# A decoder layer on 8 cores: the causal rows of the second query tile of self attention are added by VectorE instead of TensorE

**Profiler page.** One profiled execution on the slowest core, in us unless ns is written; L12 is line 12 of the kernel. 1 busy time (PEld: TensorE's weight loads), 2 busy tenths in 40 slices (PEclk: granted clock), 3 DMA queues, 4 the chain that ended last, 5 costly groups with the idle time before them and its releaser, 6 DMA issues.

```text
span 109.3 us, 2534 instructions; the slowest of 8 cores (108.5 to 109.3 us)
## 1 busy us (share of the span) xinstructions
PE 98.6 (90%) x883; PEld 75.7 (69%) x883; DVE 75.3 (69%) x255; ACT 70.0 (64%) x181; POOL 43.4 (40%) x61
## 2 busy tenths in 40 slices
PE   5999999999999698999779997989999797996891
PEld 2336757778788598999679975758678554763590
DVE  0915889865864279996774265897888497898731
ACT  5016999395868899849701137797698998991210
POOL 7150969999999999997000000000000000000000
PEclk9999999999999999999999999999999999999999
DMA  3899999999950000000000000000000000000001
GB/s 76 157 239 309 319 337 303 335 332 316 345 217 7 0 6 0 0 0 0 6 0 0 0 0 0 0 6 0 3 6 0 3 0 0 6 0 0 0 0 48
DMA packets 3180, 9.23 MB, mean 84 GB/s; under 512 B 352, under 2 KB 1632, under 8 KB 3168
## 3 DMA queue, kind: packets, MB, share of 16 engines
q1 hardware_dynamic: 3168, 9.08, 26.9%
HBM read 8.94 MB, written 0.13 MB: 83 GB/s over the span
## 4 chain that ended last, share of the span: by engine, by line
PE 65%; ACT 19%; DVE 10%; issue 3%; ACTq 0%; DVEq 0%
PE bank L346 10%; PE bank L968 8%; PE bank L973 8%; PE bank L183 8%; PE bank L464 7%; PE bank L432 6%; PE bank L375 4%; ACT ctx_kan_u L511 4%; PE bank L1017 3%; ACT ctx_kan_u L517 3%; ACT exps L335 2%; ACT probs L356 2%; PE bank L387 2%; PE bank L422 1%; ACT bank L529 1%
## 5 line engine op out<-in xcount | busy, mean ns | idle before, releaser
L749 POOL TENSOR_TENSOR spl<-spl,scaler 128x384 f32<-128x384 f32 x24 | 23.5, 1009 | 3.5 <-DMA spl<-in_spline 3.5
L346 PE MATMUL bank<-consts,exps 128*128 128x128 f32 x112 | 16.3, 278 | 1.1 <-ACT exps L335 0.8
L335 ACT ACTIVATE exps<-bank,cross_row_max 128x256 f32<-128x256 f32 x32 | 13.4, 482 | 5.1 <-DVE cross_row_max L475 5.0
L346 PEld LDWEIGHTS bank<-consts,exps 128*128 128x128 f32 x112 | 12.4, 141 | 4.6 <-ACT exps L335 3.2
L475 DVE CUSTOM_DVE_ANT_0 bank<-bank,mask_q 128x256 f32<-128x256 f32 x32 | 12.6, 455 | 3.1 <-PE bank L464 3.1
L360 DVE COPY probs<-bank 128x512 f32<-128x512 f32 x15 | 10.3, 689 | 5.8 <-PE bank L346 4.9
L335 ACT ACTIVATE exps<-bank,self_row_max 128x128 f32<-128x128 f32 (+1 forms) x32 | 11.1, 450 | 1.9 <-DVE self_row_max L442 1.9
L183 PE MATMUL bank<-idle_in 128*128 128x512 bf16 x26 | 9.0, 511 | 1.2 <-DVE idle_in L1172 1.2
L356 ACT ACTIVATE probs<-bank 128x512 f32<-128x512 f32 x13 | 7.8, 599 | 2.7 <-PE bank L346 2.6
L968 PE MATMUL bank<-x_kan_planes,spl 128*128 128x128 f32 x64 | 8.0, 278 | 1.4 <-DVE x_kan_planes L561 1.4
L464 PE MATMUL bank<-cross_k,cross_qz 32*128 32x256 f32 x64 | 9.1, 400 | 0.0
(11 more groups left out here) (137 smaller groups left out, 193.6 us busy)
## 6 DMA issues: line engine op xcount, KB each, us to landing
spl<-in_spline SPq DMA_DIRECT2D x6, 768.0 KB, 13.1
out_w<-in_out_w SPq DMA_DIRECT2D x1, 640.0 KB, 21.3
scaler<-in_scaler SPq DMA_DIRECT2D x3, 192.0 KB, 7.7
base<-in_base SPq DMA_DIRECT2D x1, 576.0 KB, 15.6
rope_c<-in_rope SPq DMA_DIRECT2D x1, 576.0 KB, 19.7
ffn_i<-in_ffn SPq DMA_DIRECT2D x1, 576.0 KB, 21.4
uniform<-in_uniform SPq DMA_DIRECT2D x1, 256.0 KB, 8.0
mask_q<-in_mask_q SPq DMA_DIRECT2D x1, 256.0 KB, 19.8
```

Of the source, the lines that this page charges most:

```text
L335: last = nc.scalar.activation(exps[u % len(exps)][:, g * w:(g + 1) * w], bank[:, g * w:(g + 1) * w], ACT.Exp, bias=self.row_max[t][:, h:h ...
L346: last = nc.tensor.transpose(banks[self.turn_bank[u]][:, b * P:(b + 1) * P], exps[u % len(exps)][:, b * P:(b + 1) * P], ident)
L749: nc.gpsimd.tensor_tensor(dst, kan_w(r, c), scaler[:, r], ALU.mult).then_inc(done, 1)
```

**Old kernel.**

- time, median of 3 runs: 111.22 us (111.13 to 111.35)
- the profiled execution's own time: 111.13 us
- its span on the slowest core: 109.3 us (all cores 108.5 to 109.3)
- TensorE matmul busy: 98.6 us (90%)
- VectorE busy: 75.3 us (69%)
- ScalarE busy: 70.0 us (64%)
- GpSimd busy: 43.4 us (40%)
- granted TensorE clock: 1.0 on all cores (0.999 on one)

**Task.**

```python
def _L0_attn_ref(x, qk_w, qk_b, v_w, cproj_w, resid_gain, skip_gain, centre_gain):
    ...
    scores = jnp.einsum('bhqd,bhkd->bhqk', q, k) / jnp.sqrt(jnp.float32(hd))
    causal = jnp.tril(jnp.ones((s, s), dtype=bool))
    neg = jnp.finfo(scores.dtype).min
    scores = jnp.where(causal, scores, neg)
    attn = jax.nn.softmax(scores, axis=-1)
    ...
    new_attn = resid_gain * attn + skip_gain * eye[None, None] - centre_gain * uniform[None, None]
    out = jnp.einsum('bhqk,bhkd->bhqd', new_attn, v)
    ...
x = x + _L0_attn_ref(_layernorm(x, axis=-1), ...)
x = x + _L0_xattn_ref(_layernorm(x, axis=-1), ctx_1024, ctx_1024, mask_SxS2_ff0, ...)
x = x + _L0_ffn_ref(_layernorm(x, axis=-1), ...)
```

**Patch.** For the second tile the bf16 products are left out, and the first score product of each bank starts the accumulation. VectorE's one reduction for each unit becomes two fused operations, one for each head: each adds the causal row (128 zeros and the 128 causal values) to the scores in the bank and takes their maximum, not negated. The exponentials of these units have the scale -1.0 for it. The causal constant in DRAM and SBUF doubles from 64 KB to 128 KB. The first tile stays as it was.

```diff
--- before.py
+++ after.py
@@ -128,7 +128,7 @@
         vw, w_proj = attn_w[:, 0:D], attn_w[:, D:2 * D]
         gains = attn_w[:, 2 * D:].rearrange("p (n h) -> p n h", n=3)
         uniform = sb("uniform", [P, NT, S])
-        causal_f = sb("causal_f", [P, P])
+        causal_f = sb("causal_f", [P, NT * P])
         ctx_t = sb("ctx_t", [P, S])
         scaler = sb("scaler", [P, 3, 3 * D])
         base = sb("base", [P, 3, 3 * D])
@@ -414,14 +414,12 @@
 
             def pe_scores(self, pe, units):
 
+                t = self.units[units[0]][0]
                 for u in units:
-                    t, lane, part = self.units[u]
-                    nh = self.heads(t)
                     self.await_scores_free(pe, u)
-                    o = banks[self.score_bank[u]][:].rearrange("p (g k) -> p g k", g=nh)
-                    nc.tensor.matmul(o[:, :, t * P:(t + 1) * P], ident_b[:], causal_b[:].unsqueeze(1).broadcast_to([P, nh, P]),
-                                     start=True, stop=False, skip_group_check=True)
-                t = self.units[units[0]][0]
+                    if t == 0:
+                        nc.tensor.matmul(banks[self.score_bank[u]][:].rearrange("p (g k) -> p g k", g=HG), ident_b[:],
+                                         causal_b[:].unsqueeze(1).broadcast_to([P, HG, P]), start=True, stop=False, skip_group_check=True)
                 await_(pe, self.qz_ready, t)
                 pe.wait_ge(self.k_ready, 1)
                 nh, n_keys = self.heads(t), (t + 1) * P
@@ -430,7 +428,7 @@
                         _, lane, part = self.units[u]
                         o = banks[self.score_bank[u]][:].rearrange("p (g k) -> p g k", g=nh)
                         last = nc.tensor.matmul(o[:, g, :], self.qz[t][self.rows(lane), part * nh + g, :], self.k[self.rows(lane), 0:n_keys],
-                                                start=False, stop=(g == nh - 1), skip_group_check=True)
+                                                start=(t == 1 and g == 0), stop=(g == nh - 1), skip_group_check=True)
                         if g == nh - 1:
                             last.then_inc(self.s_ready, 1)
 
@@ -439,8 +437,16 @@
                 nh = self.heads(t)
                 self.dve_max_waits(dve, u)
                 h = lane * HG + part * nh
-                nc.vector.tensor_reduce(self.row_max[t][:, h:h + nh], banks[self.score_bank[u]][:].rearrange("p (g k) -> p g k", g=nh),
-                                        AX.X, ALU.max, negate=True).then_inc(self.s_max, 1)
+                o = banks[self.score_bank[u]][:].rearrange("p (g k) -> p g k", g=nh)
+                if t == 0:
+                    nc.vector.tensor_reduce(self.row_max[t][:, h:h + nh], o, AX.X, ALU.max, negate=True).then_inc(self.s_max, 1)
+                    return
+                if u == HL:
+                    dve.wait_ge(ld["causal"], 16)
+                for g in range(nh):
+                    last = nc.vector.tensor_tensor_reduce(o[:, g, :], o[:, g, :], causal_f[:], -1.0, LARGE, ALU.add, ALU.min,
+                                                          self.row_max[t][:, h + g:h + g + 1])
+                last.then_inc(self.s_max, 1)
 
         class CrossAttention(Attention):
 
@@ -735,7 +741,7 @@
                 pool.wait_ge(ld["consts"], 16)
                 nc.gpsimd.tensor_copy(ident_b[:], ident)
                 pool.wait_ge(ld["causal"], 16)
-                nc.gpsimd.tensor_copy(causal_b[:], causal_f[:]).then_inc(cast, 1)
+                nc.gpsimd.tensor_copy(causal_b[:], causal_f[:, P:2 * P]).then_inc(cast, 1)
 
                 pool.wait_ge(ld["attn"], 16)
                 for n, dst in ((0, wv[:]), (1, wv_centre[:]), (2, wv_skip[:])):
@@ -841,19 +847,19 @@
                 self_att.act_exp(act, 2, 1.0)
                 extra_to_sbuf()
                 self_att.act_exp(act, 3, 1.0)
-                self_att.act_exp(act, 4, 1.0)
-                self_att.act_exp(act, 5, 1.0)
+                self_att.act_exp(act, 4, -1.0)
+                self_att.act_exp(act, 5, -1.0)
                 self_att.act_copy(act, 4)
-                self_att.act_exp(act, 6, 1.0)
+                self_att.act_exp(act, 6, -1.0)
                 self_att.act_values(act, 0)
-                self_att.act_exp(act, 7, 1.0)
+                self_att.act_exp(act, 7, -1.0)
                 self_att.act_copy(act, 6)
                 self_att.act_flip_out(act, 0)
-                self_att.act_exp(act, 8, 1.0)
-                self_att.act_exp(act, 9, 1.0)
+                self_att.act_exp(act, 8, -1.0)
+                self_att.act_exp(act, 9, -1.0)
                 self_att.act_copy(act, 8)
-                self_att.act_exp(act, 10, 1.0)
-                self_att.act_exp(act, 11, 1.0)
+                self_att.act_exp(act, 10, -1.0)
+                self_att.act_exp(act, 11, -1.0)
                 self_att.act_copy(act, 10)
                 self_att.act_copy(act, 11)
                 ctx_kan.act_fold(act, 1, 0)
@@ -1303,7 +1309,7 @@
         "x": tiles(x),
         "consts": np.concatenate([np.eye(P, dtype=np.float32), i["L0_attn_qk_w"], COLS, i["L0_attn_qk_b"].reshape(2, P).T], axis=1),
         "attn_w": np.concatenate([i["L0_attn_v_w"], i["L0_attn_cproj_w"], *gains], axis=1),
-        "uniform": UNIFORM, "causal": CAUSAL, "ctx_t": i["ctx_1024"][core].T, "rope": ROPE,
+        "uniform": UNIFORM, "causal": np.concatenate([np.zeros_like(CAUSAL), CAUSAL], axis=1), "ctx_t": i["ctx_1024"][core].T, "rope": ROPE,
         "scaler": pieces(heads(i["L0_xattn_qkv_scaler"])),
         "base": pieces(heads(i["L0_xattn_qkv_base_w"])).reshape(P, -1),
         "spline": spline.reshape(P, 3, 2, -1),

```

**Effect.** Faster: a run takes 0.56% less time than it did.

The changed kernel takes 110.58 us (median; 110.22 to 110.76) against 111.13 us for the kernel before (110.97 to 111.35), ratio 0.9944 with a 95% interval of 0.9927 to 0.9960. By that ratio it is 0.62 us faster, with 0.44 to 0.81 us inside the interval; the medians differ by 0.55 us. All times and ratios here leave out three executions of the kernel before that ran in the slow state (113.37 to 120.84 us). The granted TensorE clock is 1.0 on every core of the profiled execution, so leaving out the bf16 products did not lower it.

A forecast was written before the change was run, and what follows sets the result against it. The prediction took TensorE to bound the self-attention stage: 0.88 us of products removed less 0.15 us for small stalls gives 0.73 us, so 111.22 us becomes 110.5 us, range 110.1 to 111.2 us.

The forecast's parts named there:

- eight bf16 products at 0.22 us a pair: TensorE, second tile of self attention: removing them takes 0.22 us off the chain for each of four pairs, 0.88 us.
- VectorE's extra work: Fused maxima, second tile: a unit takes 0.77 us instead of 0.64, 1.0 us more over eight, spread where VectorE idles.
- The strongest way to the other side: Longer maxima delay most pairs by 0.26 us, 1.0 us on the path, delayed second norm: 111.6 us; chance of slower 0.09.
- The term for small stalls: Second tile's maxima, units 4 and 6 to 11: 0.15 us allowed for small stalls, taken off the 0.88 us.
- unit 4: Tightest handover: maximum ends at 20.90 us, exponentials near 21.75 us, TensorE turns them at 21.78 us; just keeps pace.
- units 6 to 11: Later units of the stage: by the same reckoning as unit 4, their maxima just keep pace with TensorE.
- The wider load: Causal constant's load: 64 KB more zeros come early, delaying the spline weights by some 0.2 us, which GpSimd can spare.
- Nothing downstream takes the gain back: After 33.25 us: chain continues through ScalarE and TensorE without work fixed to another clock; 0.73 us should reach the end.

**Why the prediction was right in direction and range, and which term was too small.**

**The gain is TensorE's work, and it was sized well.** The prediction said that TensorE works without a gap through the second tile of self attention, so that eight bf16 products at 0.22 us a pair, 0.88 us in all, come off the path. That is the main cause of the measured 0.62 us. With the products left out and VectorE's old reduction kept (the second tile is then not masked), the stretch from ScalarE's copy of the keys to its last copy of probabilities went from 24.01 to 23.28 us; with the products kept and the fused maxima added, it stayed at 24.01 us. The whole change gives 23.46 us.

The Trainium skill, in "TensorE: Matmul & The Clock Gate" under "Back-to-back issue gap", gives N/2.4 + 2.5 ns as the gap from one product of N columns to the next at the full clock, weight loads left out of account. For 256 columns that makes, as an estimate by that page, 109 ns a product and 0.22 us a pair; the trace agrees with its 0.22 us.

**VectorE's extra work mostly costs nothing, as predicted.** The sum put 1.0 us of it, 0.26 us a pair, into idle time; in the trace a pair takes VectorE 1.48 us in place of 1.20 us, 1.1 us over the four. The kernel that keeps the products and only adds this work shows no difference in the stretch. The strongest way to the other side, 0.26 us on the path for each pair, did not happen.

**The term for small stalls was too small: 0.15 us predicted, 0.33 us measured.** It stood in the prediction without a working of its own. Only unit 4 was worked out, and said to just keep pace; units 6 to 11 were taken to follow by the same reckoning. Two stalls make up what was measured.

- Unit 4, 0.22 us. The prediction had its exponentials ready at 21.75 us and TensorE there at 21.78 us. In the trace, whose clock reads 0.03 us later at the copy of the keys, they are ready at 21.91 us and TensorE is free at 21.81 us; the transposes start at 21.95 us and take 0.66 us where they took 0.59 us. Two durations had been read too short. The fused maximum was taken as 0.77 us, the spacing from one unit to the next when they follow each other; the exponentials wait for the unit's end, which is 0.87 us after its start, since no later operation hides the end of the last one. The reduction takes 0.68 us by the same measure, so the difference is 0.19 us and not 0.13. And two exponentials were taken as half of four that overlap, 0.79 us, where they take 0.85 us (from 21.06 to 21.91 us). Together these two are 0.12 us, about the amount by which the exponentials came too late. What leaves no room is the order of VectorE's program: a copy of unit 2's probabilities stands ahead of this maximum and waits for TensorE's transposes. TensorE is only one pair, 0.22 us, earlier there, but two pairs, 0.44 us, earlier where it turns unit 4. With the copy and the maximum swapped the stall disappeared and the stretch fell to 23.24 us; the kernel took 110.32 us, which the intervals can't tell from the changed kernel.
- Unit 8, 0.11 us, not foreseen. ScalarE's exponentials there stand behind its copy of the flipped output, which waits for a TensorE product. TensorE has 0.22 us less to do between that product and the transposes of unit 8. Before, unit 8's exponentials were ready an estimated 0.15 us ahead of the transposes' start (27.75 + 0.85 us against 28.75 us); now TensorE has to wait for them. The gap stays with VectorE's old short reduction in place, so it is the price of a faster TensorE and not of VectorE. That it is ScalarE's place in line was read from the trace; no run moved it.

0.88 - 0.33 = 0.55 us for the stretch, where the prediction had 0.73. The time came to 110.58 us, predicted 110.5 us. The two agree more closely than the terms do, and in part by luck: the kernel before read 111.13 us beside the change, not the 111.22 us that the prediction started from, and the gain measured by the ratio, 0.62 us, is uncertain by 0.2 us either way.

**The wider load shows no cost, as predicted.** Added to the kernel before, the wide load left the stretch at 24.02 us; the changed kernel took 110.65 us with the narrow load against 110.58 us with the wide one. The predicted delay of the spline weights by 0.2 us can't be told from the spread: GpSimd's first scaling of them starts at 10.4 to 11.7 us on the eight cores before, and at 10.7 to 12.2 us with the wide load added.

**Nothing downstream takes the gain back, as predicted.** TensorE's long run of context products starts 0.52 us earlier than before, and the last addition of the kernel 0.54 us earlier; counted from the copy of the keys it is 0.55 and 0.57 us.

**What to carry to other kernels.**

When work is taken off the engine that sets the pace, price what it meets: walk the first two or three handovers behind it and compare when the other engines' results are ready with the new arrival, because their slack shrinks by what was saved between the point where they get their input and the point where their result is needed (here 0.22 us at each of two handovers, of 0.88 us in all). For such a handover use the time from an operation's start to its result, not the spacing of a back-to-back series. If one handover misses by a little, look for an operation ahead of it in that engine's program which can wait: here a swap of two VectorE steps gave back 0.22 us of the stretch.

**What the runs showed of the hardware.**

A fused add-and-maximum on 128x256 can start every 0.33 to 0.39 us on VectorE, yet a unit of two delivers its second maximum 0.87 us after its start; one 128x512 reduction delivers after 0.68 us. The Trainium skill, in "VectorE: DVE Perf Modes" under "Two Vector instructions with no wait between them", says that an operation with an accumulator output is two instructions, the main one and a read of the accumulator. The trace agrees: each maximum has a row of 0.42 to 0.47 us and one of 0.14 us.

A stall on TensorE costs more than its gap: after 0.04 us of waiting the four transposes of unit 8 account for 0.66 us of the chain instead of 0.59 us, in the changed kernel, in that with the reduction kept and in that with the swap. For unit 4 the timelines show why. The transposes have a row of 0.66 us before and after; before the change it starts at 22.15 us, 0.06 us ahead of the end of the products in front (21.35 + 0.86 us), and after the change no work in front overlaps with it. TensorE's ends are modelled by the profile, so this 0.06 us is rough.

```profile
21.35 0.86 PE L375 MATMUL bank<-probs,self_v_aug 128*32 128x128 f32 x24
22.15 0.66 PE L346 MATMUL bank<-consts,exps 128*128 128x128 f32 x4
```
